# Keys evicted, turned and multiplied with the first memory layer in f32; retrieval split by head pairs; the weighting of a1 on VectorE

## The edit

h1 is no longer a projection with `wkm`. The keys are evicted to `kk` in f32 in every step, turned in four transposes through `b_T`, evicted again by ScalarE (`turned_k`), and multiplied head by head with the first memory layer. `wkm` and its preparation go. In the first stage ScalarE's weighted copies of the keys now read `kk` instead of the bank, and the two weighted copies of a1 go from GpSimd to VectorE (`weighted_hidden`). In the second stage the keys of the next step come ahead of the prediction, the retrieval's first product is split by head pairs around dp's turning, the combined output moves from `b_mix` to `b_vals`, and the quantisation of the tokens on VectorE goes behind the hidden gradient. Names of semaphores and buffers and the dropped functions are left out below.

```diff
@@ GpSimd
-        pool.wait_ge(weights_set, 6)
+        pool.wait_ge(weights_set, 4)
     if n < EARLY:
         pool.wait_ge(act_k, n + 1)
         weighted(kk_w[n % 3], kk[n % 2][:, :], n, pool_kw)
-    if n == 1:
-        pool.wait_ge(v_low, HG * KD)
-    if n >= 2:
-        pool.wait_ge(pe_sums, n - 1)
-    weighted(a1_w[n % 2], a1[n % 2][:, :], n, pool_aw)
...
@@ ScalarE, before the first step
-turned_keys(0, 0)
-turned_keys(0, 1)
 token_squares(0)
-act.wait_ge(sg_in, 16)
-hidden_weights(0, 0)
 first_columns()
-hidden_weights(0, 1)
 token_squares(1)
...
@@ ScalarE, eviction of the keys
     act.wait_ge(pe_k, n + 1)
-    if n < EARLY or n >= N0:
-        nc.scalar.activation(kk[n % 2][:, :], b_mix[:, :], ACT.Copy, scale=0.5).then_inc(act_k, 1)
-        return
+    if 2 <= n < 2 + EARLY:
+        act.wait_ge(pool_kw, 2 * (n - 1))
+    nc.scalar.activation(kk[n % 2][:, :], b_mix[:, :], ACT.Copy, scale=0.5).then_inc(act_k, 1)
+def keys_columns(n):
+    act.wait_ge(pe_kT, n + 1)
+    nc.scalar.activation(turned_k[:, :], b_T[:, :], ACT.Copy, scale=2.0).then_inc(act_kT, 1)
+def weighted_keys(n, s):
+    act.wait_ge(act_k, n + 1)
     i, hg = tile_of(n), group_of(n)
-    for s in range(2):
-        for h in range(HPG):
-            hs = slice(h * DH, (h + 1) * DH)
-            ins = nc.scalar.activation(kk_w[n % 3][:, s, hs], b_mix[:, hs], ACT.Copy,
-                                       scale=hw_v[:, i, s, hg * HPG + h:hg * HPG + h + 1])
-    ins.then_inc(act_k, 1)
+    for h in range(HPG):
+        hs = slice(h * DH, (h + 1) * DH)
+        ins = nc.scalar.activation(kk_w[n % 3][:, s, hs], kk[n % 2][:, hs], ACT.Copy,
+                                   scale=tw_v[:, i, s, hg * HPG + h:hg * HPG + h + 1])
+    ins.then_inc(act_kw, 1)
...
@@ ScalarE, order of both stages
+keys(0)
+keys_columns(0)
 silu(0)
-keys(0)
+columns(*XGROUPS[1])
 one_more(0)
-columns(*XGROUPS[1])
 token_squares(2)
 rates_before()
 turned_w1()
...
     if n == 0:
         gates_before()
         columns(*XGROUPS[2])
+    keys(n + 1)
+    if n >= EARLY:
+        weighted_keys(n, 1)
+    keys_columns(n + 1)
     if n == N0 - 1:
         square_weights(n - 1)
-    if n + 1 == EARLY:
-        act.wait_ge(weights_set, 6)
-    keys(n + 1)
-    silu(n + 1)
-    if n == 0:
-        for k in range(KD):
-            turned_keys(1, k)
     act.wait_ge(pe_dpT, n + 1)
     nc.scalar.activation(turned[:, :], b_T[:, :], ACT.Copy).then_inc(act_dpT, 1)
+    silu(n + 1)
     one_more(n + 1)
-    if n == 0:
-        for k in range(KD):
-            hidden_weights(1, k)
+    if n + 1 == EARLY:
+        act.wait_ge(weights_set, 4)
+    if EARLY <= n + 1 < N0:
+        weighted_keys(n + 1, 0)
     if n > 0:
         square_weights(n - 1 if n < N0 - 1 else n)
     if n in COMBINED_AT:
...
     r = n - N0
     act.wait_ge(pe_a1T, n + 1)
     nc.scalar.activation(turned[:, :], b_T[:, :], ACT.Copy).then_inc(act_a1T, 1)
-    if n == N0:
-        momentum_forward(1)
     if n < LAST:
-        silu(n + 1)
+        keys(n + 1)
+    else:
+        queries(r)
     if (n, 0) in TURNS:
         turn((n, 0))
     if r == 0:
         square_weights(QUANTISED_AT[n])
     if n < LAST:
-        keys(n + 1)
-    else:
-        queries(r)
+        keys_columns(n + 1)
     act.wait_ge(pe_dpT, n + 1)
     nc.scalar.activation(turned[:, :], b_T[:, :], ACT.Copy).then_inc(act_dpT, 1)
+    if r == 0:
+        momentum_forward(1)
     if r > 0 and n in QUANTISED_AT:
         square_weights(QUANTISED_AT[n])
+    if n < LAST:
+        silu(n + 1)
+    if r >= 1:
+        retrieve_x(r - 1)
     if n < LAST:
         one_more(n + 1)
     if n in X_AT:
         square_tokens(X_AT[n])
...
@@ VectorE
-    hidden_weights_low(0, k)
...
-dve.wait_ge(k_last_in, 16)
-for k in range(KD):
-    keys_high(1, k)
-for k in range(KD):
-    keys_low(1, k)
-dve.wait_ge(v_in[1], 16)
-for k in range(KD):
-    values_high(1, k)
...
+def weighted_hidden(n):
+    i, hg = tile_of(n), group_of(n)
+    dve.wait_ge(act_a1, n + 1)
+    if n == 1:
+        dve.wait_ge(v_low, HG * KD)
+    if n >= 2:
+        dve.wait_ge(pe_sums, n - 1)
+    for s in range(2):
+        w = tw_v[:, i, s, hg * HPG:(hg + 1) * HPG, None].broadcast_to([P, HPG, DH])
+        nc.vector.tensor_tensor(heads(a1_w[n % 2][:, s, :]), heads(a1[n % 2][:, :]), w, ALU.mult).then_inc(dve_aw, 1)
 for n in range(N0):
     if n == PRE + 1:
         updates_forward(0)
     if n > 0:
         output_gradient(n)
+        weighted_hidden(n)
...
+        weighted_hidden(0)
         dve.wait_ge(logits_pe, 2)
         nc.vector.tensor_copy(lrg_v[:, PRE:T, 0, :], logits_v[:, PRE:T, 2, :])
         nc.vector.tensor_copy(lrg_v[:, PRE:T, 1, :], own_logits.rearrange("p (t h) -> p t h", t=OWN)).then_inc(logits_out, 1)
         chunk_logits_out(PRE, T)
-        for k in range(KD):
-            hidden_weights_low(1, k)
-        for k in range(KD):
-            values_low(1, k)
         dve.wait_ge(gam_in, 16)
         nc.vector.tensor_scalar(gam[:, :], gam[:, :], 1.0, None, ALU.add).then_inc(gam_set, 1)
     if n == PRE + 1:
...
             nc.vector.tensor_scalar(wq_v[:, k, :], wq_v[:, k, :], rg[:, k:k + 1], None, ALU.mult).then_inc(wq_scaled, 1)
     if n > 0:
         go(piece)
+    if n == 0:
+        dve.wait_ge(v_in[1], 16)
+        for k in range(KD):
+            values_high(1, k)
+        for k in range(KD):
+            values_low(1, k)
+    if n == 1:
+        dve.wait_ge(k_last_in, 16)
+        for k in range(KD):
+            keys_high(1, k)
+        for k in range(KD):
+            keys_low(1, k)
...
-        go(tokens)
     if r == 0:
         go(piece)
     elif n in QUANTISED_AT:
...
     if r == 0:
         dve.wait_ge(act_mid, 4)
     hidden_gradient(n)
+    if n in X_AT:
+        go(tokens)
...
@@ TensorE
+def keys_columns(n):
+    pe.wait_ge(act_k, n + 1)
+    transpose_heads(kk[n % 2]).then_inc(pe_kT, 1)
 def h1(n):
     if n > 0:
         pe.wait_ge(act_th, n)
-    if n in (0, PRE):
-        pe.wait_ge(wkm_low, KD * (group_of(n) + 1))
     if n >= N0 + 2:
         pe.wait_ge(dve_m, 8 * (n - N0) - 10)
-    project(b_h1, n, wkm_v, group_of(n) * GW).then_inc(pe_h1, 1)
+    pe.wait_ge(act_kT, n + 1)
+    for h in range(HPG):
+        hs = slice(h * DH, (h + 1) * DH)
+        ins = mm(b_h1[:, hs], turned_k[:, hs], w01[:, 0:DH], start=True, stop=True)
+    ins.then_inc(pe_h1, 1)
...
-    for h in (2 * pair + e for pair in pairs for e in range(2)):
-        if h % 2 == 0:
-            pe.wait_ge(pool_W, 4 * r + h + 2)
+    for pair in pairs:
         for c in range(CPT):
-            q = slice(h * DH + c * C, h * DH + (c + 1) * C)
-            ins = mm(b_x[:, q], W_v[:, hg * HPG + h, c, 0:DH], qT[hg][:, q], start=True, stop=True)
+            pe.wait_ge(pool_W, 4 * r + 2 * pair + c + 1)
+            for h in (2 * pair, 2 * pair + 1):
+                q = slice(h * DH + c * C, h * DH + (c + 1) * C)
+                ins = mm(b_x[:, q], W_v[:, hg * HPG + h, c, 0:DH], qT[hg][:, q], start=True, stop=True)
     if pairs[-1] == 1:
         ins.then_inc(pe_x, 1)
 def retrieve_vals(r):
     hg = r % HG
     pe.wait_ge(act_ax, r + 1)
+    if r >= 1:
+        pe.wait_ge(dve_res, r)
...
+keep_clock(unused, 6)
+tokens_to_columns(*XGROUPS[0])
 keep_clock(unused, 4)
+keys(0)
+keep_clock(unused, 6)
+keys_columns(0)
 pe.wait_ge(w0_in, 16)
-for k in range(KD):
-    hidden_weights(0, k)
-tokens_to_columns(*XGROUPS[0])
 keep_clock(unused, 6)
-keys(0)
 h1(0)
-keep_clock(unused, 8)
+keep_clock(unused, 6)
...
-    else:
-        pe.wait_ge(act_k, 1)
     keys(n + 1)
     if n == 0:
         pe.wait_ge(const_set, CONSTS)
...
         pe.wait_ge(gate_act, CPT)
         pe.wait_ge(w1T_set, 1)
         tokens_to_columns(*XGROUPS[2])
-    h1(n + 1)
+    keys_columns(n + 1)
     if n == 0:
         for t in range(PRE, PRE + OWN // 2):
             logits(t)
-        pe.wait_ge(yT_set, XT)
-        pe.wait_ge(k_last_in, 16)
-        for k in range(KD):
-            turned_keys(1, k)
     if n == 1:
         pe.wait_ge(logits_out, 3)
-        pe.wait_ge(wkm_low, HG * KD)
         chunk_sums(1)
+        pe.wait_ge(sums_out, CPT)
+    if n >= 1:
+        gradient_sums(n - 1, 0)
     pe.wait_ge(dve_dp, n + 1)
+    pe.wait_ge(act_kT, n + 2)
     transpose_heads(dp[n % 2]).then_inc(pe_dpT, 1)
+    h1(n + 1)
     if n == 0:
         for t in range(PRE + OWN // 2, T):
             logits(t)
-        for k in range(KD):
-            hidden_weights(1, k)
-    if n >= 1:
-        if n == 1:
-            pe.wait_ge(sums_out, CPT)
-        gradient_sums(n - 1, 0)
     pe.wait_ge(act_dpT, n + 1)
-    pe.wait_ge(act_k, n + 2)
     back_through_w1()
     if n == 0:
...
-    if n < LAST and r != 1:
-        h1(n + 1)
+    if r == 0:
+        pe.wait_ge(dve_dh1, n)
+    else:
+        pe.wait_ge(act_q, r)
+    if n < LAST:
+        keys(n + 1)
+    else:
+        queries(n)
     pe.wait_ge(act_a1T, n + 1)
     if (n, 0) in TURNS:
         turn((n, 0))
     prediction()
-    if r == 1:
-        h1(n + 1)
```

(73 more changed lines are left out.)

## What the kernel has to compute

```python
def _L0_attn_ref(seq, ...):            # per batch row: 1024 tokens, width 256, 8 heads of 128, chunks of 64
    ss = _rmsnorm(seq, store_norm_g)
    lr = sigmoid(ss @ w_step) * MAX_LR                       # one rate per token and head
    mom_gate, decay = sigmoid(cmean @ w_mom), sigmoid(cmean @ w_decay)    # one per chunk and head
    keys, values = split(ss @ w_kv, 2)
    def chunk_loss(ws, k, lrc, v):
        pred = silu(k @ ws[0]) @ ws[1]                       # a memory of two 128x128 layers
        return sum(mean((pred - v) ** 2, axis=-1) * lrc)
    grads = vmap(grad(chunk_loss))(mem_ws, keys, lr, values) # for every chunk and head
    momentum = assoc_scan(mom_gate, -grads); updates = assoc_scan(1 - decay, momentum)
    q = split_heads(_rmsnorm(seq, retrieve_norm_g) shifted by 63 @ w_q)
    x = q @ (mem_w0 + updates[0]); vals = silu(x) @ (mem_w1 + updates[1])
    return (rmsnorm(vals) * (mh_gamma + 1) * gate) @ w_combine
x = layernorm(x + _L0_attn_ref(x, ...))
x = layernorm(x + _L0_ffn_ref(x, ...))                       # blockwise FP4: gate, up, silu, down
```

## Baseline

| | us |
|---|---|
| median time, 3 runs | 290.55 |
| time of the profiled execution | 290.05 |
| span of its slowest core (core 7), which the profile shows | 288.3 |
| busy in the span: TensorE (PE) | 273.1 (95%) |
| VectorE (DVE) | 231.2 (80%) |
| ScalarE (ACT) | 127.4 (44%) |
| GpSimd (POOL) | 107.8 (37%) |
| busy in 30 to 45 us: PE, DVE, ACT, POOL | 13.99, 14.43, 7.65, 11.00 of 15 |
| busy in 75 to 90 us | 15.00, 9.43, 7.54, 5.06 of 15 |
| busy in 160 to 180 us | 19.36, 18.97, 7.19, 9.73 of 20 |
| busy in 200 to 220 us | 20.00, 13.93, 8.48, 6.35 of 20 |

### One profiled run, no edit

How to read it: one execution, slowest core, us unless ns; L and a number is a source line. 1 busy time by engine, 2 the same in 40 slices (tenths; PEclk the granted TensorE clock), 3 DMA queues, 4 the chain that set the end, 5 groups by cost and what they waited for, 6 DMA issues and landing times.

```text
span 288.3 us, 5439 instructions; the slowest of 8 cores (286.1 to 288.3 us)
## 1 busy us (share of the span) xinstructions
PE 273.1 (95%) x2035; PEld 237.9 (83%) x2035; DVE 231.2 (80%) x518; ACT 127.4 (44%) x322; POOL 107.8 (37%) x135
## 2 busy tenths in 40 slices
PE   5999989999999999989999999999999999997993
PEld 5897969999989899877989889998889896774662
DVE  0648998797768784798979989798965979899985
ACT  2575454854582450625253342616334242525430
POOL 3182765155145020133534526174341526320112
PEclk9999999999999999999999999999999999999999
DMA  6899420000000000000000000000000000000002
GB/s 150 180 297 271 169 72 1 2 0 2 0 0 2 0 1 2 1 2 0 2 0 2 1 2 0 2 0 2 1 2 0 2 2 0 0 5 0 0 0 73
DMA packets 8249, 9.03 MB, mean 31 GB/s; under 512 B 1888, under 2 KB 6688, under 8 KB 8224
## 3 DMA queue, kind: packets, MB, share of 16 engines
q1 hardware_dynamic: 8224, 8.69, 10.8%
HBM read 8.17 MB, written 0.52 MB: 30 GB/s over the span
## 4 chain that ended last, share of the span: by engine, by line
PE 69%; DVE 19%; issue 5%; ACT 3%; DMA 2%; POOL 1%; POOLq 0%; SPq 0%; DVEq 0%; ACTq 0%
PE bank L1279 18%; PE bank L1342 9%; PE bank L1306 5%; PE bank L1363 5%; PE bank L1410 5%; PE bank L1318 4%; PE bank L1312 4%; PE bank L1375 4%; PE bank L1426 3%; PE bank L1398 3%; PE bank L1384 3%; PE bank L1355 2%; DMA W<-L_attn_w_kv 2%; DVE U L1038 1%; PE bank L1241 1%
## 5 line engine op out<-in xcount | busy, mean ns | idle before, releaser
L434 POOL TENSOR_TENSOR W<-U,w 128x512 f32<-128x512 f32 x32 | 41.3, 1290 | 29.6 <-DVE U L1038 29.5
L1038 DVE SCALAR_TENSOR_TENSOR U<-U,gates,mom 128x256 f32<-128x256 f32 x64 | 31.4, 531 | 0.0
L1025 DVE SCALAR_TENSOR_TENSOR mom<-mom,gates,bank 128x256 f32<-128x256 f32 x64 | 27.6, 472 | 1.2 <-PE bank L1410 1.2
L1279 PE MATMUL bank<-wkv_high,cur_high 128*128 128x512 f32 x64 | 28.0, 437 | 0.5 <-DVE cur_low L821 0.4
L416 POOL TENSOR_TENSOR vrs<-vss,neghalf 128x4 f32<-128x4 f32 x8 | 8.3, 1042 | 45.3 <-DVE vss L913 45.3
L1279 PE MATMUL bank<-wkv_low,cur_high 128*128 128x512 f32 x64 | 25.3, 395 | 0.0
L1279 PE MATMUL bank<-wkv_high,cur_low 128*128 128x512 f32 x64 | 25.3, 395 | 0.0
L1426 PE MATMUL bank<-wgu,raw_gate 128*128 128x320 f32 (+1 forms) x64 | 20.7, 464 | 0.6 <-ACT raw_gate L601 0.6
L400 POOL CAST cur_high<-yT 128x256 fp32r<-128x256 f32 x11 | 5.9, 541 | 40.4 <-PE bank L1279 28.3
L1312 PE MATMUL bank<-w,turned 128*128 128x128 f32 x128 | 17.3, 278 | 0.0
L1318 PE MATMUL bank<-w1T,turned 128*128 128x128 f32 x128 | 17.3, 278 | 0.0
(11 more groups left out here) (200 smaller groups left out, 721.4 us busy)
## 6 DMA issues: line engine op xcount, KB each, us to landing
W<-L_attn_w_kv SPq DMA_DIRECT2D x2, 512.0 KB, 8.6
mom<-L_attn_w_combine SPq DMA_DIRECT2D x1, 1024.0 KB, 13.2
wq<-L_attn_w_q SPq DMA_DIRECT2D x1, 1024.0 KB, 14.4
raw_down<-L_ffn_w_down SPq DMA_DIRECT2D x1, 704.0 KB, 10.5
raw_gate<-L_ffn_w_gate SPq DMA_DIRECT2D x1, 640.0 KB, 8.9
raw_up<-L_ffn_w_up SPq DMA_DIRECT2D x1, 640.0 KB, 8.4
W<-L_attn_w_kv SPq DMA_DIRECT2D x2, 256.0 KB, 4.2
wgu<-window SPq DMA_DIRECT2D x1, 512.0 KB, 7.6
```

Of the source, the lines that this page charges most:

```text
L434: nc.gpsimd.tensor_tensor(W_v[:, h:h + 2, c, :], u, w01[:, None, :].broadcast_to([P, 2, 2 * DH]), ALU.add).then_inc(pool_W, 1)
L1025: nc.vector.scalar_tensor_tensor(out=mom_v[:, h, :], in0=mom_v[:, h, :], scalar=gates_v[:, h, chunk:chunk + 1], in1=dW_bank[pair][c][:, e ...
L1038: nc.vector.scalar_tensor_tensor(out=u_new, in0=u_old, scalar=gates_v[:, H + h, chunk:chunk + 1], in1=mom_v[:, h, :], op0=ALU.mult, op1=AL ...
L1279: ins = mm(dst[:, :], cur_v[load % 2][x][:, k, :], w[y][:, k, c0:c0 + GW], start=(k == 0 and j == 0), stop=(stop and k == KD - 1 and j == ...
```

## Forecast, written ahead of the run

TensorE was taken to set the pace where the change acts. Gains of 3.7 + 2.8 + 1.5 + 1.5 less 3 of new waits made about 6.5 us less: 284.0 us, range 279.0 to 289.5.

## Timing with the edit

Run time went up by 2.2%.

The changed kernel takes 295.72 us (median of 4 runs, 295.54 to 299.92), the kernel before 290.40 us beside it. The ratio is 1.0215, with a 95% interval of 1.0164 to 1.0266: the change made the kernel about 5 us slower. The profiled execution took 295.54 us, its slowest core (core 6) 293.7.

The account below looks back on a forecast made before the run.

Parts of the forecast that it names:

- the order without stalls before dp's turning should give about 1.5: First stage: VectorE has 5.6 of 15 us idle, so an order without stalls before dp's turning gains about 1.5 us.
- a way to a slower kernel, near 293 us: Longer ScalarE chain and VectorE's new passes leave TensorE waiting, 1 us per second-stage step, half per first; slower: chance 0.16.
- The gain of 0.23 us in each step: TensorE, 16 steps: turning and multiplying keys costs 1.25 us against the projection's 1.48, gaining 3.7 us in all.
- The preparation that leaves step 1: Second head group's preparation leaves the first step: 2.03 us of products plus an estimated 0.9, about 2.8 us gained.
- The start: At the start the same preparation goes, but the inputs' arrival limits there; a gain of 1.5 us was taken.
- VectorE's new passes: First stage: two weighted a1 copies per step, about 1.3 us, mostly regained as quantising beside GpSimd took 1.28, without 0.56.
- The second stage's new waits: Second stage: tighter order around ScalarE's evictions and silu adds some 0.4 us of waits in each of 8 steps, 3 us.

## Review

### Why the prediction was wrong

**The measured outcome and its main cause.** The change was forecast to bring 290.55 us down to 284.0, and the kernel went to 295.72. The main cause is two pauses of TensorE, made by where the change put work in the queues of VectorE and ScalarE. In step 2 of 16 TensorE waits 3.05 us for VectorE (1.0 before), and on six of eight cores the granted clock is at half for a while after it, so that the step grows by 1.8 to 4.6 us, 3.2 on average of the cores. In step 9 it waits 1.87 us for ScalarE, and the step grows by 2.0. With the splits of the weights, step 2's weighted copies of a1 and one square put elsewhere, and no arithmetic taken out, the kernel took 290.20 us: 5.5 us less, level with before (ratio 1.0013, 1.0000 to 1.0026). That is still 6.2 us above the forecast: the pauses explain the slowdown, and of the rest of the miss 3.7 us are a gain in every step that did not exist and about 3 a start that came later instead of earlier (both below).

**The step that failed: "the order without stalls before dp's turning should give about 1.5" in the first stage.** It was argued from average room, as VectorE was idle for 5.6 of 15 us in the middle of that stage. But step 2 is not the middle: from 30 to 45 us, the end of step 1 and most of step 2, VectorE had been busy for 14.43 of 15 us before. In the changed order 3.9 us of weight splits stand right ahead of its dp (2.8 before), two weighted copies of a1 (1.28 us) right behind it, and the copies of the gate sums, which TensorE newly wants ahead of dp's turning, behind these. And TensorE comes to that wait 3.7 us into the step, where it came to dp's turning after 5.1 before, as h1's work now stands behind. With the copies alone put ahead of the weighted a1, the wait fell from 3.05 to 1.85 us; with the splits moved too, to 0.52. The queue could have been read off the diff, one instruction after the other. The prediction did name a way to a slower kernel, near 293 us: TensorE waiting half a microsecond in each step of the first stage and a full one in each of the second. It was not that either: steps 4 to 6 did not grow, steps 10 to 15 grew by 0.15 us each on average, and the new waits sit nearly all in steps 1, 2 and 9.

**The gain of 0.23 us in each step did not exist.** The prediction took a projection as 1.48 us from start to start, four transposes as 0.44 and the f32 product as 0.81. In the trace of the changed kernel the new product takes 0.89, to the start of the next f32 product, and the transposes 0.45; moreover the product with the second memory layer, ahead of them, grew from 0.81 to 0.89, as f32 transposes now follow it instead of an f32r projection, and the product with the turned second layer from 0.81 to 0.87: it starts at 77.99 us on core 7, when ScalarE's eviction of the turned dp has just ended (77.30 and 0.60 us), where before 16 products stood between the two. Together 0.45 + 0.89 + 0.08 + 0.06 = 1.48, which is what the projection cost. Hence a step of 10.43 or 10.44 us before and after. The 0.81 was the distance to a projection and didn't carry over to an f32 neighbour.

**The preparation that leaves step 1** was taken as 2.8 us and gave 1.72 (15.18 to 13.46): right in kind, but TensorE newly waits 0.87 us in that step for the keys, which ScalarE evicts behind turned tokens. The forecast had no wait there.

**The start** was to gain 1.5 us and lost 1.5 (first turning of a1 at 19.96 us on average before, 21.50 after). The removed preparation had filled TensorE's wait for the tokens: without it TensorE stands idle (4.54 us at a stretch on core 7), the first projection starts only 0.4 us earlier on average, and its first product takes 0.76 or 0.77 us on every core instead of 0.47, at the low clock after the idle time. With that time filled by idle transposes, on top of the repaired order, the way from the first projection to the first turning fell from 11.32 to 10.07 us, against 9.19 before; for the 0.9 that stays the chain of the first keys (eviction, turning, eviction, product) is the likely reason, not tried by itself. The transposes were no cure: the kernel took 292.87 us with them, as on four cores the low clock then followed the 0.87 us pause of step 1, which grew from 13.46 us to between 14.98 and 18.29.

**VectorE's new passes** were said to be mostly paid back by less contention with GpSimd. That held in sum: from 45 to 120 us VectorE is busy for 56.5 us on core 7 before and after, though the weighted a1 of six steps, 1.28 us each, were added. But it met contention in the one place that mattered: the two high halves that took 2.52 us in step 2 beside GpSimd take 0.87 without it. The Trainium skill ("SBUF — State Buffer", section "Who interferes with whom") says that VectorE and GpSimd share a pair of ports that one instruction holds to its end; the trace agrees, the pass ending 0.3 us behind GpSimd's two (38.28 and 37.99).

**The second stage's new waits** were put at 3 us, 0.4 in each of eight steps. On core 7, whose clock was whole, steps 9 to 15 grew by 2.9 us together, which is near in size only by chance. TensorE's pauses in them (those over 0.15 us) went from 2.27 to 4.05 us, by about as much as the one new wait of step 9, 1.86 us there; the other 0.87 us of growth, in steps 10 to 15, was not traced. In step 9 ScalarE's eviction of the turned keys stood behind a square that waited for VectorE. With the square put behind the eviction, that step fell from 13.75 to 12.65 us; the remaining 0.78 us of waiting are the eviction itself.

### What to carry to other kernels

When work moves to another engine or another place in its queue, write that queue out around each consumer that TensorE waits for, in the busiest step and not in the average one: two or three microseconds of weight splitting in front of a 0.7 us operation decide the step. A wait that is added for a bank (here dp's turning behind the eviction of the keys) ties together everything that stands in front of it on the other engine. And a duration from start to start belongs to a pair of neighbours; for a replacement, take it where the same kind of work follows. Here 0.08 us at each of two products and a wait of 0.06 made up nearly all of the 0.23 us that each step was to gain.

### What the runs showed of the hardware

- An f32 product of eight recorded passes (128x128) took 0.81 us to the start of an f32r projection, where nothing had to be waited for, and 0.89 to the start of f32 transposes.
- A pause of 3.05 us of TensorE was followed by the low clock on six cores and not on the other two, one of 1.85 us by the low clock on four cores and not on the other four, and idle time of 0.87 us, in the run with more idle transposes, by the low clock on four cores and not on the other four. In the run without these transposes the same 0.87 us left the clock whole on all eight.
- With idle transposes that kept the clock up at the start the kernel was slower (292.87 against 290.20 us): on four cores the low clock came in step 1 instead.
